# A four-stage kernel on one core: another prologue order, division steps apart, and the second half ordered anew on eight banks

**Profile.** The page is one execution under the profiler, slowest core; times in us unless marked ns, Lnnn a source line. Parts: engine busy times, 40 slices in busy tenths (PEclk is TensorE's granted clock), DMA queues, the critical chain, the costliest instruction groups (busy, mean ns, idle before and its releaser), DMA issues.

```text
span 664.8 us, 8682 instructions
## 1 busy us (share of the span) xinstructions
PE 590.7 (89%) x2345; PEld 354.2 (53%) x2345; DVE 547.8 (82%) x1708; ACT 546.8 (82%) x1070; POOL 382.4 (58%) x466
## 2 busy tenths in 40 slices
PE   3569999999999999899999999999988887877874
PEld 2236556556656655455555666655454454545463
DVE  7676686787778778988777896789989999999993
ACT  2958988999899899889999988979998888974341
POOL 6253457445663747753553586785654669485452
PEclk9959999999999999999999999999998998998896
DMA  9100000000000000000000000000000000000002
GB/s 269 53 0 2 0 1 20 1 28 1 0 21 0 1 29 0 0 5 0 1 1 0 0 1 2 0 2 0 1 0 1 0 1 15 2 16 17 16 1 63
DMA packets 13104, 9.64 MB, mean 15 GB/s; under 512 B 960, under 2 KB 11648, under 8 KB 13056
## 3 DMA queue, kind: packets, MB, share of 16 engines
q1 hardware_dynamic: 13056, 9.09, 4.6%
HBM read 6.99 MB, written 2.10 MB: 14 GB/s over the span
## 4 chain that ended last, share of the span: by engine, by line
PE 39%; ACT 24%; DVE 23%; POOL 6%; issue 6%; DMA 1%; SPq 1%; POOLq 0%; DVEq 0%; ACTq 0%
PE bank L933 10%; PE bank L870 5%; ACT L573 4%; PE bank L922 3%; PE bank L924 3%; PE bank L923 3%; ACT rT L544 3%; PE bank L898 3%; PE bank L905 3%; PE bank L888 3%; PE bank L1027 2%; DVE res L1213 2%; DVE qx L1517 2%; PE bank L893 2%; PE bank L1036 2%
## 5 line engine op out<-in xcount | busy, mean ns | idle before, releaser
L922 PE MATMUL bank<-x1h,w1h 128*128 128x512 f32 x128 | 85.4, 667 | 2.8 <-DVE x1l L1363 2.2
L332 POOL TENSOR_SCALAR ve<-mv 128x4 f32<-128x4 f32 x32 | 18.8, 589 | 88.7 <-DVE mv L1350 88.2
L933 PE MATMUL bank<-rT,iT 128*128 128x512 f32 x128 | 65.4, 592 | 0.0
L933 PE MATMUL bank<-hS,iT 128*128 128x512 f32 x128 | 65.3, 593 | 0.0
L1330 DVE BATCH_NORM_STATS2 st<-bank 128x6 f32<-128x128 f32 x128 | 28.4, 285 | 33.1 <-PE bank L870 33.1
L544 ACT ACTIVATE hS<-bank,vb_sb 128x512 f32<-128x512 f32 x64 | 44.0, 687 | 13.7 <-PE bank L924 13.5
L924 PE MATMUL bank<-x1h,w1l 128*128 128x512 f32 x128 | 50.7, 396 | 0.0
L923 PE MATMUL bank<-x1l,w1h 128*128 128x512 f32 x128 | 50.6, 395 | 0.0
L1090 PE MATMUL bank<-wguT,xT 128*128 128x352 f32 x128 | 45.1, 485 | 5.3 <-DVE res L1213 1.5
L544 ACT ACTIVATE rT<-bank,vb_sb 128x512 f32<-128x512 f32 x64 | 43.7, 687 | 1.5 <-PE bank L924 1.4
L315 POOL TENSOR_TENSOR r<-a,xT 128x512 f32<-128x512 f32 x16 | 20.5, 1280 | 37.2 <-ACT a L540 37.1
(11 more groups left out here) (275 smaller groups left out, 1882.0 us busy)
## 6 DMA issues: line engine op xcount, KB each, us to landing
res<-in_x SPq DMA_DIRECT2D x8, 256.0 KB, 4.4
iT<-in_w SPq DMA_DIRECT2D x8, 256.0 KB, 3.1
out_x<-res SPq DMA_DIRECT2D x8, 256.0 KB, 2.3
iT<-in_wa SPq DMA_DIRECT2D x4, 193.5 KB, 3.2
q_sb<-in_q SPq DMA_DIRECT2D x2, 256.0 KB, 4.8
s_sb<-in_s SPq DMA_DIRECT2D x2, 256.0 KB, 5.5
iT<-in_wo SPq DMA_DIRECT2D x4, 64.0 KB, 1.8
wgu_sb<-in_wgu SPq DMA_DIRECT2D x2, 128.0 KB, 4.7
```

The lines of the kernel that those rows point to most:

```text
L922: pe.matmul(bank[c % 2][:], hi, x1h[n % 2][:], start=True, stop=False)
L933: mm = pe.matmul(bank[2][:], w2s[n // NB % 2][:, c * P:(c + 1) * P], hq4[c][:], start=(c == 0), stop=(c == K - 1))
```

**Old kernel.**

- median of 3 runs: 667.6 us (665.61 to 668.19)
- profiled execution: its own time: 666.63 us
- profiled execution: span in the trace: 664.8 us
- TensorE busy, share of the span: 590.7 us, 89%
- VectorE busy: 547.8 us, 82%
- ScalarE busy: 546.8 us, 82%
- GpSimd busy: 382.4 us, 58%
- mean granted TensorE clock: 0.969 of full

**Computes.**

```python
x = x + ln(linear_attention_stack(ln(x)))   # 4 blocks: q, k, v, Q*KV/(Q*Ksum), Wo, gelu twice, ln, W1, gelu, W2, gelu, ln
x = x + ln(quantised_ffn(ln(x)))            # h = ln(x); silu(h @ w1 + b) @ w2 + b, half of it added to x; int weights dequantised
x = x + ln(gated_scan(ln(x)))               # r, i = sigmoid(x Wr), sigmoid(x Wi); a = exp(8 r log_sigmoid(l))
                                            # h[t] = a[t] h[t-1] + sqrt(1 - a[t]^2) * i * x
x = x + ln(fp4_ffn(ln(x)))                  # silu(gate) * up, then down; activations and weights rounded
                                            # to FP4 in blocks of 16 with a scale of max|x|/6
```

**Modification.** In the prologue the loads of w1, wo and the vectors come behind four sequences of x instead of two; GpSimd computes the inverse deviation before the negated mean, and splits w1 after sequence 4 instead of 3; the first slots of all engines are written out as lists, in which the first q and k matmuls alternate with the first transposes. In the quantisation, the scale and its inverse for x are computed in the divide pass, and for h the inverse is a pass of its own. The 15 keep_busy matmuls go, and bank 7 joins the tables. From about step 15 of 32 on, all lists are written anew, and some passes change engine. On VectorE the second half has center_e 3 times instead of 7, magic_h 2 instead of 5, stats_d 1 instead of 4, copy_h 1 instead of 3, stats_1 2 instead of 4, center_x 2 instead of 3, and more of center_h (6, was 4), stats_a (6, was 4), stats_3 (3, was 1), copy_z (4, was 2), rescale_x (2, was 0), lift_h (4, was 3), lift_x (2, was 1), stats_s (2, was 1), scale_h (5, was 4), copy_e (2, was 1). The loads of lambda's logarithm on ScalarE move from behind a pair's exponentials to a table switch of their own, and two switches between the exponential's and gelu's tables go.

```diff
-B_A = (4, 6, 4, 6, 4, 6, 4, 6)
-B_H = (5, 0, 0, 6, 6, 2, 1, 5)
...
+B_A = (6, 4, 6, 6, 0, 4, 0, 0)
+B_H = (7, 4, 2, 1, 6, 1, 2, 3)
...
@@ -228,6 +228,7 @@
                 sp.dma_start(tok(row(res, b)), x[b].rearrange("(c p) d -> p c d", p=P)).then_inc(x_in[b], 16)
                 if b == 1:
                     sp.dma_start(was[0], wa[0]).then_inc(wa_in[0], 16)
+                if b == 3:
                     sp.dma_start(w1s, w1[0]).then_inc(s["w1_in"], 16)
                     sp.dma_start(wos, wo[0]).then_inc(s["wo_in"], 16)
                     sp.dma_start(vb_sb[:], vb).then_inc(s["vb_in"], 16)
@@ -293,11 +294,12 @@
             def inv_in(n):
                 if n < NB:
                     pool.wait_ge(s["stats_ready"], n + 1)
+                    inv_std(n, n % 2, EPS)
                     pool.tensor_scalar(nmu0[:, n, :], mv[:, n % 2, :, 0], -1.0, None, ALU.mult)\
                         .then_inc(s["mu0_done"], 1)
-                    inv_std(n, n % 2, EPS)
-                if n == 3:
+                if n == 4:
                     split_w1(0)
+                if n == 7:
                     constants()
 
             def split_w1(i):
-            for t in range(-4, 16):
+            inv_in(0); inv_in(1); inv_in(2); inv_in(3); inv_in(4); inv_in(5); sum1(0); sum1(1); inv1(0); inv1(1)
+            inv_in(6); round1(0); inv_in(7); round1(1); sum1(2); sum1(3); inv1(2); inv1(3); sum2(0); round1(2)
+            round1(3); inv2(0); sum1(4); sum2(1); sum1(5); inv1(4); inv1(5); inv2(1); round1(4); sum2(2); inv2(2)
+            round1(5); sum1(6)
+            for t in range(10, 17):
...
...
-            sum2(29); inv2(29); gain_h(1, VAR); sum2(30); inv_a(3, VAR); inv2(30); ratio_h(0, SUM); gain_h(2, SUM)
-            inv_a(4, VAR); sum2(31); inv_a(5, SUM); gain_h(3, VAR); inv2(31); inv_a(6, VAR); ratio_h(1, VAR)
-            gain_h(4, VAR); ratio_h(2, SUM); gain_h(5, SUM); inv_d(0, VAR); ratio_h(3, VAR); gain_h(6, VAR)
-            inv_2(0, VAR); inv_a(7, SUM); inv_d(1, SUM); gain_h(7, SUM); inv_2(1, VAR); inv_d(2, VAR)
-            ratio_h(4, VAR); inv_2(2, VAR); inv_s(0, SUM); inv_3(0, VAR); inv_d(3, VAR); ratio_h(5, SUM); lift_x(0)
-            rescale_x(0); inv_2(3, VAR); inv_d(4, VAR); inv_s(1, SUM); inv_3(1, SUM); inv_2(4, SUM); inv_s(2, SUM)
-            lift_x(1); rescale_x(1); inv_3(2, SUM); inv_d(5, SUM); rescale_h(0); ratio_h(6, VAR); lift_x(2)
-            inv_2(5, SUM); rescale_x(2); inv_d(6, SUM); ratio_h(7, SUM); inv_s(3, SUM); inv_2(6, SUM); inv_3(3, SUM)
-            lift_h(1, hs_done=1); inv_d(7, SUM); rescale_x(3); inv_s(4, VAR); rescale_h(1); inv_2(7, SUM)
-            inv_o(0, SUM); inv_3(4, SUM); inv_s(5, SUM); lift_h(2); inv_3(5, SUM); lift_x(4, xs_done=4); rescale_x(4)
...
+            sum2(29); ratio_h(0, SUM); gain_h(1, SUM); gain_h(2, SUM); inv_a(3, VAR); inv2(29); sum2(30)
+            inv_a(4, VAR); gain_h(3, SUM); gain_h(4, VAR); sum2(31); inv2(30); inv_d(0, SUM); ratio_h(1, SUM)
+            inv_a(5, SUM); inv_2(0, VAR); ratio_h(2, SUM); gain_h(5, SUM); inv_d(1, SUM); inv_a(6, VAR); inv2(31)
+            inv_2(1, VAR); inv_d(2, VAR); ratio_h(3, SUM); inv_s(0, SUM); inv_2(2, VAR); inv_3(0, VAR)
+            ratio_h(4, VAR); inv_d(3, SUM); gain_h(6, VAR); inv_2(3, VAR); inv_a(7, VAR); ratio_h(5, SUM); lift_x(0)
+            rescale_x(0); inv_s(1, VAR); inv_s(2, VAR); gain_h(7, SUM); inv_3(1, VAR); inv_d(4, SUM); inv_3(2, VAR)
+            ratio_h(6, VAR); ratio_h(7, SUM); lift_x(1); rescale_x(1); inv_2(4, SUM); inv_d(5, SUM); inv_s(3, SUM)
+            lift_x(2); rescale_x(2); inv_2(5, SUM); inv_3(3, SUM); rescale_h(0); lift_x(3); inv_d(6, SUM)
+            rescale_x(3); inv_d(7, SUM); inv_2(6, SUM); inv_2(7, SUM); inv_s(4, SUM); rescale_h(1); inv_s(5, SUM)
+            inv_3(4, SUM); lift_h(2, hs_done=2); inv_3(5, SUM); rescale_x(4); inv_o(0, SUM); inv_s(6, SUM)
...
-            for t in range(-4, 8):
+            copy_in(0); relu_q(0); exp_q(0); copy_in(1); relu_k(0); exp_k(0); relu_q(1); copy_in(2); exp_q(1)
+            relu_k(1); copy_in(3); exp_k(1); log_z(0); exp_z(0); log_z(1); exp_z(1); gelu_table(0); gelu_a(0)
+            gelu_b(0); gelu_a(1); gelu_b(1); relu_q(2); exp_table(0); exp_q(2); relu_q(3); exp_q(3); copy_in(4)
+            scale1(0); copy_in(5); scale1(1); relu_k(2); exp_k(2); relu_k(3); copy_in(6); exp_k(3); log_z(2)
...
+            exp_q(8)
+            for t in range(2, 8):
                 slot(t)
             def square(n, src, acc, done, off=None):
...
-            for t in range(-4, 11):
+            turn_in(0); q(0); turn_in(1); k(0); turn_in(2); q(1); turn_in(3); k(1); v(0); v(1); q(2); wo_(0); wo_(1)
+            turn_in(4); turn_in(5); in1(0); q(3); in1(1); out1(0); out1(1); k(2); k(3); turn_in(6); v(2); up(0, 0)
...
+            up(2, 1); wo_(5); up(2, 2); down(2, 0); in1(4); out2(0); up(2, 3); down(2, 1); in1(5); down(2, 2)
+            up(3, 0)
+            for t in range(2, 11):
                 slot(t)
...
-            def keep_busy(times):
-
-                for _ in range(times):
-                    pe.matmul(bank[7][:], ident[:], w1f[:], start=True, stop=True)
 
...
-            after(pe, dict(x1_ready=STEPS, kv_done=STEPS, w1f_step=5)); keep_busy(1); turn_e(2, rr_done=4)
-            gate_i(1, silu_done=19); fc1(5, 0, s_added=1); gate_r(2, xT_ready=3)
-            gate_i(2, rr_done=2); keep_busy(1); fc2(4, silu_done=20); fc1(5, 1, r_done=3); keep_busy(1)
-            turn_z(4, zT_ready=5); fc1(5, 2, hT_ready=7); fc1(5, 3, i_done=2); turn_q(0, rr_done=5)
...
-            gate_r(7, xT_ready=8); turn_hq(1, 2, o_added=1); gate_i(7, sg_done=10)
-            gate_up(3, 1, sg_done=13, i_done=7); gate_up(3, 2, hb_done=13, s_added=6)
-            gate_up(3, 3, i_done=8, r_done=8); down_o(1, t_ready=6); turn_hq(2, 0, sg_done=16)
...
+            turn_e(3, silu_done=2); turn_z(4, zT_ready=5); turn_s(2, silu_done=22); gate_r(3, silu_done=23)
+            gate_i(3, hT_ready=7); turn_q(0, rr_done=5); fc1(6, 0, r_done=4); fc1(6, 1, i_done=4); fc2(5, s_added=2)
+            gate_up(0, 0, xq_ready=1, s_added=3); fc1(6, 2, silu_done=24); gate_up(0, 1, zT_ready=6, xT_ready=4)
+            gate_up(0, 2, a_added=8, sg_done=1); turn_z(5, sg_done=2); gate_up(0, 3, silu_done=26)
...
@@ -1251,6 +1270,7 @@
                 if n >= NB:
                     return
                 dve.wait_ge(x_in[n], 16)
+                need(dve, "mu0_done", n - 1)
                 stats(n, row(res, n), st, mv, "stats_ready")
                 if n == 1:
                     biases(0)
...
-            for t in range(-4, 13):
+            stats_in(0); stats_in(1); norm_in(0); stats_in(2); norm_in(1); stats_in(3); norm_in(2); stats_in(4)
+            norm_in(3); q_round(0); stats_in(5); q_side(0); q_round(1); k_side(0); q_side(1); k_side(1); v_side(0)
+            z_side(0); v_side(1); z_side(1); norm_in(4); norm_in(5); stats_in(6); stats1(0); stats1(1); q_round(2)
+            norm1(0); norm1(1); norm_in(6); q_side(2); q_round(3); stats_in(7); q_side(3); rest1(0); k_side(2)
...
+            norm1(4); stats2b(1); norm1(5); norm2b(1); rest1(4); q_round(6); q_side(6); k_side(6); q_round(7)
+            q_side(7); k_side(7); v_side(6); z_side(6); stats2b(2); v_side(7); z_side(7); rest1(5); norm2b(2)
@@ -1507,9 +1537,13 @@
                 after(dve, by)
                 affine(n, xc[n % 2], rs_3, off3, "x_normed")
 
+            def scale(mx, sc, blocks):
+
+                step(dve.tensor_scalar(sc[:, 0:blocks], mx[:, 0:blocks], 1.0 / 6.0, 1e-12, ALU.mult, ALU.max))
+
             def scales(mx, sc, inv, blocks):
 
-                step(dve.tensor_scalar(sc[:, 0:blocks], mx[:, 0:blocks], 1.0 / 6.0, 1e-12, ALU.mult, ALU.max))
+                scale(mx, sc, blocks)
                 return dve.reciprocal(inv[:, 0:blocks], sc[:, 0:blocks])
 
             def divide(dst, src, inv, blocks):
@@ -1521,12 +1555,12 @@
 
                 return dve.tensor_scalar(m.bitcast(I32), x.bitcast(I32), 0x7F800000, None, ALU.bitwise_and)
 
-            def scales_x(n):
+            def peak_x(n):
                 p = n % 2
                 dve.wait_ge(s["x_normed"], n + 1)
                 need(dve, "xq_done", n - 1)
-                step(dve.tensor_reduce(amaxx[:], blocked(xc[p], C * XB), AX.X, ALU.max, apply_absolute_value=True))
-                scales(amaxx, sclx[p], sinvx, C * XB).then_inc(s["xa_done"], 1)
+                dve.tensor_reduce(amaxx[:], blocked(xc[p], C * XB), AX.X, ALU.max, apply_absolute_value=True)\
+                   .then_inc(s["xa_done"], 1)
 
             def divide_x(n):
                 p = n % 2
@@ -1534,6 +1568,7 @@
                 if n < 2:
                     dve.wait_ge(s["sum1_done" if n == 0 else "in1_done"], STEPS - 1)
                     dve.wait_ge(s["w1f_step"], 5)
+                step(scales(amaxx, sclx[p], sinvx, C * XB))
                 step(divide(blocked(qxx[p], C * XB), blocked(xc[p], C * XB), sinvx, C * XB))
 
             def magic_x(n):
@@ -1583,7 +1618,10 @@
 
```

(146 more changed lines are left out.)

246 lines of the change are left out of this document (87 added, 159 removed).

**After the run.** Faster: a run takes 2.6% less time than it did.

The kernel after took 649.65 us (median of 4 runs, 647.94 to 653.61) against 667.89 us before on the same chip: a ratio of 0.974, 95% interval 0.969 to 0.979. It is faster by 18 us, where 8 were forecast. The profiled execution has a span of 648.5 us (664.8 before).

A forecast was written before the change was run, and what follows sets the result against it. TensorE was taken to bound the attention stack and VectorE the second half; 667.6 less 3 (prologue), 3 (VectorE work) and 2 (idle time) gave 659.6 us. Predicted 659.5 us, between 647 and 670.

The forecast's parts named there:

- TensorE is full through the attention stack, so the prologue's saving reaches the end: Attention stack: TensorE busy 97.34 of 100 us at full clock, so whatever the prologue saves moves everything behind it forward.
- The prologue saves 3 us: Prologue: VectorE's first q pass, at 19.85 us, was expected some 4 us earlier, of which 3 us should reach the end.
- The third sequence's late transfer is worth about 2 us to it: Prologue: x's third sequence waits for a transfer issued at 4.67 us behind five loads, now issued later; worth about 2 us.
- VectorE binds the second half, so its work and its idle time are what can be saved there: 3 and 2 us: Second half: VectorE busy 28.89 and 28.47 of 30 us; about 3 us net work saved, 2 us of idle time won.
- passes that leave VectorE: Second half: center_e (6.75 us) and magic_h (2.7 us) passes leave VectorE, others come against them; about 3 us net.
- idle time won by a better order and an eighth bank: Second half: of VectorE's some 10 us idle over 230 us, better order and an eighth bank may win 2.
- The fillers count for nothing, and the clock is the risk: Second half: 15 filler matmuls cost TensorE 13 us, but it does not bind, so nothing counted; without them the clock may stay low.
- The rival: Second half: without fillers the clock stays low, TensorE's 20.53 us stretch past 30, some 680 us; chance of slower 0.12.

**Why the direction was right and the size was not.**

The kernel came out 18.2 us faster (667.89 to 649.65 us), where 8 were forecast. The main cause is the new order of the first passes: with the new prologue alone the kernel took 659.33 us against 667.19, 7.9 us less. The second is that VectorE meets GpSimd's long passes less often in the second half, which is worth about 5 us, an estimate with a wide margin. The forecast put the first at 3 us and did not have the second.

**TensorE is full through the attention stack, so the prologue's saving reaches the end.** Right. In the trace of the kernel with the new prologue alone the lead is 7.5 us at the ninth step of the stack and 7.5 us at the end of the span, and between 300 and 400 us TensorE is busy 98.27 of 100 us after the change.

**The prologue saves 3 us.** This term was mis-sized; it is 7.9 us. For the first pair of sequences the figures were right: VectorE's first q pass, expected some 4 us earlier, starts at 15.72 instead of 19.85 us, and the second step's last VectorE pass at 26.64 instead of 29.84 us, 3.2 us earlier. The step that failed was to stop there, as if the passes behind it kept their distances. The lists of the next steps are new too, and the lead grew to 8.8 us by the ninth step. Before, TensorE's transposes for the second sequence (out1) stood behind a k matmul that waited and then ran 2.07 us at the lower clock; the two sequences' transposes came 3.85 us apart, and now come 1.34 us apart. The granted clock of the first 50 us rose from 0.83 to 0.90, where TensorE is busy 31.94 us instead of 25.89; it is 0.90 in all four traces with the new order, and 0.78 to 0.84 in the four with the old one. How the gain divides between the order and the clock that follows from it was not separated.

**The third sequence's late transfer is worth about 2 us to it.** Wrong, and of little weight: that sequence's statistics start at 7.61 instead of 8.56 us, 1.0 us earlier, and with the loads, the inverse deviations and the split of w1 changed alone the kernel took 666.68 us against 667.19, 0.5 us less.

**VectorE binds the second half, so its work and its idle time are what can be saved there: 3 and 2 us.** VectorE does bind it, but its busy time was taken for work: the time for which GpSimd's long passes hold VectorE's instructions had no term, and that is the other step that failed. In the kernel before, a scale of 88 elements in a partition takes 0.20 us when alone and 2.31 us when GpSimd's rescale of 1,408 elements is under way, ending 0.06 us after it; four groups of such instructions together carried some 11 us of holding (8 x 0.41 for the scales of h, 8 x 0.42 for those of x, 32 x 0.074 for the sums into res, 28 x 0.081 for center_e, each the mean before less the mean without GpSimd's traffic). The new order starts most of them clear of GpSimd's long passes, or as one ends: the scale of h fell from 609 to 201 ns. That this costs time was shown by giving GpSimd passes of the same length that hardly touch SBUF: the kernel before gained 9.2 us, and the changed kernel 4.1. The difference, 5.1 us, is what the new order wins by keeping clear; as the 4.1 us are uncertain by as much again, it may be anything from nothing to some 10 us. VectorE's busy time points the same way: it fell by 11.9 us in the kernel before (547.8 to 535.9) and by 4.8 us in the changed one (534.5 to 529.7), so 7.1 us less of it is held. A hint stood in the trace of the kernel before: center_e's instruction, 422 ns in its group, took 337 ns in another group of the same line and shape, and the forecast used 422 ns as the price of the work.

```profile
L1401 DVE TENSOR_SCALAR xT<-res,rs_g,off 128x128 f32<-128x128 f32 x8 | 2.2, 337 | 0.0
```

The page "SBUF — State Buffer" of the Trainium skill, section "Who interferes with whom", states this conflict, and that the side that comes second is held until the other ends. The trace agrees, with the ends of the 2.31 us scale and of GpSimd's rescale 0.06 us apart.

**What remains.** 18.2 less 7.9 and 5.1 leaves some 5 us, where the forecast had 3 for passes that leave VectorE and 2 for idle time won by a better order and an eighth bank. The traces bear out the first and not the second. (The 10 us of idle time that the 2 were to come from were read off two stretches; from 440 us to the end VectorE was idle 22 us before, 10.7 of them in the last 25 us.) Beside the kernel with the new prologue alone, the changed one has 9.9 us less of VectorE's busy time (544.4 to 534.5) in a span 8.8 us shorter (657.3 to 648.5). Of the 9.9 us, 7.1 are the held time and 2.8 are left for passes that went to other engines; VectorE's idle time did not shrink (112.9 and 114.0 us). No run shows this share of the time by itself, and the eighth bank's part in it is open. The division steps set apart are not the reason: joined again in the changed kernel they gave 650.49 us, against 649.65.

**The fillers count for nothing, and the clock is the risk.** The first half was right: without the 15 matmuls the kernel before took 667.43 us, ratio 1.0004 (0.9983 to 1.0026). The rival, that the clock falls and TensorE's work then stretches past the time there is, was right in its first step only: the granted clock of that kernel went to 0.83 in 550 to 610 us, but TensorE was still idle 8 to 10 us of every 30. In the changed kernel, at 0.83 in 550 to 580 us, it is idle 8 us.

**What to carry to other kernels.**

Where a full engine follows a prologue, follow the new order until the lead stops growing, not only through the first pass: here 3.2 us became 8.8. Busy time of VectorE is not all work while GpSimd runs long passes over SBUF (11.9 of 547.8 us here): compare the mean of a group with its shortest instruction or with another group of the same shape, and look at what GpSimd was doing at the long ones. To see what the conflict costs, give GpSimd something equally long that leaves SBUF alone.

**What the runs showed of the hardware that was not expected.**

Not every GpSimd instruction holds VectorE. The same instruction, a scale of x, took 0.17 us in the middle of a power of 4 columns, and 1.38 us behind a lift of 1,408. After the change:

```profile
483.91 1.01 POOL L395 TENSOR_TENSOR rs<-ve,nhalf 128x4 f32<-128x4 f32 x1
484.19 0.17 DVE L1542 TENSOR_SCALAR sclx<-amaxx 128x32 f32<-128x32 f32 x1
```

Before the change:

```profile
563.47 3.17 POOL L456 TENSOR_TENSOR qx<-qx,qm 128x1408 f32<-128x1408 f32 x1
...
565.29 1.38 DVE L1512 TENSOR_SCALAR sclx<-amaxx 128x32 f32<-128x32 f32 x1
```

The page "SBUF — State Buffer" of the Trainium skill, section "Who interferes with whom", has the pair held for the whole instruction; by these rows that does not go for GpSimd's power of 4 columns, and the measurement decides.

Not every VectorE instruction is held either. In the changed kernel VectorE's maximum over 1,408 columns starts at 620.80 us, inside a lift of GpSimd from 619.29 to 622.47 us, and takes 1.62 us; the eight such maxima take 1.60 to 1.62 us.
